# Routing for the mixture of experts moved into the cross-attention iterations and the first expert slots

## The diff under test

The routing loses its own stage. Batches 0 to 7 are routed in cross iterations 14 to 17 (`route_cross_tensor`, `route_cross_vector`, `route_cross_scalar`), normalised and split low on GpSimd; batches 8 to 15 in expert slots 2 to 13, one batch per slot, on VectorE, with TensorE's part between the up and down products of the slot. For this the first 17 slots are unrolled instead of 3. The layer norm comes in two halves of 8 batches. The weights of a group are stored as they come, the up product of pair 0 starts in the last cross iteration, and the first loads of weights wait for two groups instead of four. At the end of self-attention the closing turns and products of the last batch are set among the cross maxima of batch 1, which use three banks instead of two, and two of the four fills with ones go from VectorE to GpSimd. Tiles are placed anew so that what lives at the same time does not overlap.

```diff
--- before.py
+++ after.py
...
@@ -26,7 +26,7 @@
 LD_COMP = 16 * 10
 LD_ATTN = 16 * 14
 LD_CONSTS = 16 * 28
-LN_TURNS = ((0, 4), (4, 8), (8, 16), (0, 8), (8, 16), (0, 16))
+LN_TURNS = ((0, 4), (4, 8), (8, 16), (0, 8), (8, 16), (0, 8), (8, 16))
...
@@ -737,7 +740,7 @@
                 last.then_inc(S("out_done"), 1)
 
             pe.wait_ge(S("ld_attn"), LD_ATTN)
-            for b in BATCHES:
+            for b in range(-1, B):
...
@@ -750,11 +753,6 @@
                         query_transposes(pe, b + 1)
                     if u == 2 and n:
                         block_scores(b + 1)
-                    if b == B and u == 0:
-                        cross_shift_transposes(pe, 0)
-                    if b == B and u in (0, 2, 5, 9):
-                        for m in {0: (0, 1), 2: (2, 3), 5: (4, 5), 9: (6, 7)}[u]:
-                            cross_max_scores(pe, 1, m)
                     if u == 3:
                         if q:
                             values(b, 0)
@@ -798,6 +796,18 @@
                             pv_transposes(b, WINDOW)
                         if n:
                             row_transposes(b + 1)
+            values(B - 1, 5)
+            cross_shift_transposes(pe, 0)
+            cross_max_scores(pe, 1, 0)
+            pv_transposes(B - 1, FINE)
+            cross_max_scores(pe, 1, 1)
+            cross_max_scores(pe, 1, 2)
+            out_transposes(B - 1)
+            cross_max_scores(pe, 1, 3)
+            cross_max_scores(pe, 1, 4)
+            out_project(B - 1)
+            for m in range(5, XH):
+                cross_max_scores(pe, 1, m)
 
 
...
@@ -1035,17 +1045,18 @@
                 if b == -1:
                     comp_values_vector(dve)
                 if b == B:
-                    for m in range(2):
-                        cross_reduce_max(dve, 1, m)
+                    cross_reduce_max(dve, 1, 0)
                 if l:
                     add_branch(b - 1, FINE)
-                if 13 <= b < B:
-                    cross_ones(dve, b - 13)
+                if b == 13:
+                    cross_ones(dve, 0)
+                if b == B - 1:
+                    cross_ones(dve, 1)
                 if b == B - 1:
                     for m in range(4):
                         cross_reduce_max(dve, 0, m)
                 if b == B:
-                    for m in range(2, 6):
+                    for m in range(1, 5):
                         cross_reduce_max(dve, 1, m)
                 if n:
                     for m in range(4):
@@ -1071,11 +1082,8 @@
                         cross_reduce_max(dve, 0, m)
                 if q:
                     add_branch(b, WINDOW)
-                if b == B - 1:
-                    dve.wait_ge(S("cout_done"), B)
-                    cross_ones(dve, 3)
                 if b == B:
-                    for m in range(6, 8):
+                    for m in range(5, 8):
                         cross_reduce_max(dve, 1, m)
 
 
...
@@ -1226,6 +1234,8 @@
                     cross_query_low(pool, 2)
                 if 11 <= b < B - 1:
                     cross_zero_queries(pool, b - 11)
+                if b == B - 1:
+                    cross_ones_late(pool)
 
 
...
         XSCORE = [bank[0], bank[1]]
-        XMAX = [bank[2], bank[3]]
+        XMAX = [bank[2], bank[3], bank[6]]
         XPV, XT, XOUT = bank[4], bank[5], bank[7]
         MAX_ORDER = (0, 2, 1, 3)
 
...
@@ -1312,9 +1340,11 @@
                         sp.wait_ge(S(f"ld_heads{p}"), 128 * (b // 2))
                     if b >= 4:
                         sp.wait_ge(S("xscore_done"), XH * (b - 3))
-                    if b < 4:
+                    if b < 2:
                         sp.wait_ge(S("keys_zeroed"), b + 1)
                         sp.wait_ge(S("query_zeroed"), b + 1)
+                    elif b < 4:
+                        sp.wait_ge(S("query_zeroed"), b + 3)
                     load_keys(b, p, s)
                     sp.wait_ge(S(f"xq_out{p}"), 32 * (b // 2 + 1))
                     load_queries(b, p, s)
@@ -1326,13 +1356,15 @@
             if b == 0 and m == 0:
                 for n in range(2):
                     pe.wait_ge(S(f"smax_read{n}"), 4 * B)
+                pe.wait_ge(S("rows_f_kept"), B)
             if m == 0:
                 pe.wait_ge(S(f"ld_heads{b % 2}"), 128 * (b // 2 + 1))
-            if 4 * b + m // 2:
-                pe.wait_ge(S(f"xmax_read{m % 2}"), 4 * b + m // 2)
+            g = XH * b + m
+            if g >= 3:
+                pe.wait_ge(S("xmax_read"), g - 2)
             for n in range(2):
                 k = 2 * (pair % 2) + n
-                last = nc.tensor.matmul(XMAX[m % 2][:, n * D:n * D + D],
+                last = nc.tensor.matmul(XMAX[g % 3][:, n * D:n * D + D],
                                         query_x[s][0:XROWS, k, pair // 2, c * 128:c * 128 + 128],
                                         keys_x[s][0:XROWS, k, :], start=True, stop=True)
             last.then_inc(S("xmax_scored"), 1)
@@ -1343,14 +1375,13 @@
                 dve.wait_ge(S("xmaxT_done"), b - 1)
             hs = 2 * MAX_ORDER[m % 4]
             nc.vector.tensor_reduce(xmax[b % 2][:, m // 4, hs:hs + 2],
-                                    XMAX[m % 2][:].rearrange("p (h n) -> p h n", h=2),
-                                    AX, ALU.max).then_inc(S(f"xmax_read{m % 2}"), 1)
+                                    XMAX[(XH * b + m) % 3][:].rearrange("p (h n) -> p h n", h=2),
+                                    AX, ALU.max).then_inc(S("xmax_read"), 1)
 
         def cross_shift_transposes(pe, b):
             if b == 0:
                 pe.wait_ge(S("cout_kept"), B)
-            for n in range(2):
-                pe.wait_ge(S(f"xmax_read{n}"), 4 * b + 4)
+            pe.wait_ge(S("xmax_read"), XH * b + XH)
             if b >= 2:
                 pe.wait_ge(S("xvalue_ready"), b - 1)
             for c in range(2):
...
@@ -1393,6 +1424,12 @@
             pool.wait_ge(S("rawT_done"), (5, 9, 13, 16)[s])
             nc.gpsimd.memset(query_x[s][:].bitcast(F32), 0.0).then_inc(S("query_zeroed"), 1)
 
+        def cross_ones_late(pool):
+            pool.wait_ge(S("cout_done"), B)
+            nc.gpsimd.memset(keys_x[2][:].bitcast(F32), 1.0).then_inc(S("query_zeroed"), 1)
+            pool.wait_ge(S("pv_done"), 6 * B - 5)
+            nc.gpsimd.memset(keys_x[3][:].bitcast(F32), 1.0).then_inc(S("query_zeroed"), 1)
+
         def cross_ones(dve, s):
             nc.vector.memset(keys_x[s][:].bitcast(F32), 1.0).then_inc(S("keys_zeroed"), 1)
...
@@ -1448,9 +1489,12 @@
                 last.then_inc(S("xturned"), 1)
 
             pe.wait_ge(S("prob_ready"), UNITS * B)
-            pe.wait_ge(S("pv_kept"), 2 * B)
-            pe.wait_ge(S("attn_added"), B)
+            pe.wait_ge(S("ld_cross"), 16)
             for i in range(B + 2):
+                if i == B + 1:
+                    pe.wait_ge(S("x_lo_ready"), 2 * ROUTED)
+                    moe_up(pe, 0, 0, 0, 0)
+                    route_turn_weights(pe, 1)
                 for u in range(XH):
                     if i < B:
                         score(i, u)
@@ -1466,6 +1510,7 @@
                         ctx_transposes(i)
                     if u == 6 and 0 <= i - 2 < B:
                         turn_back(i - 2)
+                    route_cross_tensor(pe, i, u)
 
 
...
@@ -1503,6 +1548,8 @@
                         keep_values(i)
                     if u == 6 and 0 <= i - 1 < B:
                         keep_pv(i - 1)
+                    route_cross_scalar(act, i, u)
+            route_keep_weights(act, 1)
 
 
...
@@ -1535,6 +1584,11 @@
                     ln_open(dve, 5)
                 if i == 2:
                     ln_close(dve, 5)
+                if i == 10:
+                    nc.vector.memset(combine[:], 0.0)
+                    ln_open(dve, 6)
+                if i == 11:
+                    ln_close(dve, 6)
                 for u in range(XH):
                     if i + 2 < B:
                         cross_reduce_max(dve, i + 2, u)
@@ -1544,6 +1598,7 @@
                         residual(i - 2)
                     if u == 7 and 0 <= i - 2 < B:
                         next_stats(i - 2)
+                    route_cross_vector(dve, i, u)
 
 
...
@@ -1551,28 +1606,19 @@
                 cross_query(pool, b)
                 cross_query_low(pool, b - 1)
             cross_query_low(pool, B - 1)
+            for r in range(2 * ROUTED):
+                route_normal_pool(pool, r)
+                if r:
+                    route_low_pool(pool, r - 1)
+            route_low_pool(pool, 2 * ROUTED - 1)
 
 
 
 
         phase_memory()
-        xn4 = sb("xn4", [128, ROUTED, D])
-        xn4T = sb("xn4T", [128, ROUTED, D])
-        logits = sb("logits", [128, ROUTED, E + 1])
-        top = sb("top", [128, ROUTED, 8])
...
@@ -1591,6 +1635,160 @@
         NPASS = NT // PASS
         LAST, SHARED = NPASS * PAIRS - 1, PAIRS - 1
         assert NPASS == 2 and PAIRS % 2 == 1
+        FIRST = 17
```

(296 more changed lines are left out.)

161 lines of the change are left out of this document (13 added, 148 removed).

## The program it belongs to

```python
x = x + attention(layernorm(x), ...)              # compressed, selected and window branch, gated
x = x + cross_attention(layernorm(x), ctx, ctx)   # 8 heads, softmax over 256 features of the context
x = x + ffn(layernorm(x), ...)

def ffn(x, ...):
    shared_out = silu(x @ shared_gate_w) * (x @ shared_up_w) @ shared_down_w
    probs = softmax(x @ gate_w)                    # 64 experts
    topk_w, topk_idx = top_k(probs, 8)
    topk_w = topk_w / sum(topk_w)
    combine = zeros((T, 64)).at[arange(T)[:, None], topk_idx].add(topk_w)
    for gw, uw, dw, c in experts:
        hdn = silu(x @ gw) * (x @ uw)
        out += c[:, None] * (hdn @ dw)
    return out + sigmoid(x @ shared_expert_gate_w) * shared_out
```

## The kernel as it stood

| what | value |
|---|---|
| median of three runs | 1173.27 us |
| the profiled execution's own time | 1177.35 us |
| its span in the trace | 1175.6 us |
| busy: TensorE, its weight loads | 1092.7 us, 894.8 us |
| busy: VectorE, ScalarE, GpSimd | 615.7 us, 550.6 us, 618.8 us |
| mean granted TensorE clock, share of full | 0.957 |

### One profiled run, no edit

How to read it: one execution, slowest core, us unless ns; L and a number is a source line. 1 busy time by engine, 2 the same in 40 slices (tenths; PEclk the granted TensorE clock), 3 DMA queues, 4 the chain that set the end, 5 groups by cost and what they waited for, 6 DMA issues and landing times.

```text
span 1175.6 us, 22718 instructions
## 1 busy us (share of the span) xinstructions
PE 1092.7 (93%) x7480; PEld 894.8 (76%) x7480; DVE 615.7 (52%) x1405; ACT 550.6 (47%) x1174; POOL 618.8 (53%) x755
## 2 busy tenths in 40 slices
PE   5979999999999889999668999999999999999997
PEld 4757777677677666776457888888888888888886
DVE  7755677777876767886652333333334333333333
ACT  2426666666666536777343333333334333333332
POOL 4775656656587402210006666666666666666664
PEclk9969999999999988999759999999999999999999
DMA  5201111111101135663005343434345334444342
GB/s 131 64 1 28 29 32 38 33 38 30 40 24 46 42 68 122 159 155 65 14 30 142 95 124 98 120 101 118 104 115 145 111 110 109 114 105 114 105 119 65
DMA packets 75062, 96.98 MB, mean 82 GB/s; under 512 B 20508, under 2 KB 55964, under 8 KB 74988
## 3 DMA queue, kind: packets, MB, share of 16 engines
q1 hardware_dynamic: 74988, 96.05, 31.4%
HBM read 82.73 MB, written 13.12 MB: 82 GB/s over the span
## 4 chain that ended last, share of the span: by engine, by line
PE 58%; DVE 3%; ACT 1%; issue 1%; DMA 1%; POOL 1%; DVEq 0%; POOLq 0%; SPq 0%; ACTq 0%
PE bank L1713 29%; PE bank L1725 16%; PE bank L1407 3%; PE bank L1335 3%; PE bank L1430 3%; DVE xmax L1345 1%; PE bank L1441 1%; ACT probs L1477 0%; DMA comb<-combine_scratch 0%; PE bank L1706 0%; PE bank L1673 0%; POOL hidden L1962 0%; PE bank L1681 0%; PE bank L1447 0%; PE bank L1691 0%
## 5 line engine op out<-in xcount | busy, mean ns | idle before, releaser
L1962 POOL TENSOR_TENSOR hidden<-act_u,comb 128x512 f32<-128x512 f32 x132 | 216.5, 1640 | 250.5 <-DVE act_u L1930 135.1
L1930 DVE TENSOR_TENSOR act_u<-act_g,bank 128x512 f32<-128x512 f32 x128 | 88.1, 688 | 372.2 <-PE bank L1713 246.4
L1839 ACT ACTIVATE act_g<-bank 128x512 f32<-128x512 f32 x132 | 79.0, 598 | 334.9 <-PE bank L1713 334.9
L1713 PE MATMUL bank<-x_hi,up_hi 128*128 128x512 f32 x512 | 201.9, 394 | 3.3 <-POOL up_lo L1968 3.3
L1713 PE MATMUL bank<-x_lo,up_hi 128*128 128x512 f32 x512 | 201.2, 393 | 0.0
L1713 PE MATMUL bank<-x_hi,up_lo 128*128 128x512 f32 x512 | 199.7, 390 | 0.0
L861 ACT ACTIVATE probs<-bank 128x512 f32<-128x512 f32 x192 | 114.1, 604 | 87.0 <-PE bank L680 49.1
L1725 PE MATMUL bank<-down_hi,h_hi 128*128 128x256 f32 x528 | 150.0, 284 | 3.9 <-POOL down_lo L1972 3.9
L1725 PE MATMUL bank<-down_hi,h_lo 128*128 128x256 f32 x528 | 150.1, 284 | 0.0
L1725 PE MATMUL bank<-down_lo,h_hi 128*128 128x256 f32 x528 | 150.0, 284 | 0.0
L1713 PEld LDWEIGHTS bank<-x_hi,up_hi 128*128 128x128 f32 x512 | 97.1, 190 | 20.9 <-POOL up_lo L1968 4.0
(11 more groups left out here) (263 smaller groups left out, 2211.4 us busy)
## 6 DMA issues: line engine op xcount, KB each, us to landing
comb<-combine_scratch SPq DMA_DIRECT2D x132, 256.0 KB, 3.8
up_in<-in_w_up SPq DMA_DIRECT2D x66, 256.0 KB, 3.6
down_in<-in_w_down SPq DMA_DIRECT2D x66, 128.0 KB, 3.8
keys_x<-key_rows_x SPq DMA_DIRECT2D x32, 192.0 KB, 3.3
ctx_in<-in_ctx SPq DMA_DIRECT2D x32, 128.0 KB, 2.1
key_rows_x<-ctx_hi SPq DMA_DIRECT2D x256, 16.0 KB, 1.5
query_x<-xq_rows_hi SPq DMA_DIRECT2D x64, 64.0 KB, 3.2
key_rows_x<-ctx_lo SPq DMA_DIRECT2D x128, 16.0 KB, 1.5
```

What stands on the lines that cost most here:

```text
L1713: last = nc.tensor.matmul(out[:], wp[p][:, c, s, :], xp[:, c, t:t + 512], start=k == 0, stop=k == 5)
L1839: nc.scalar.activation(act_g[h][:], GATE[h][:], ACT.Silu).then_inc(S(f"gated{h}"), 1)
L1930: ins = nc.vector.tensor_tensor(act_u[h][:], act_g[h][:], UP[h][:], ALU.mult)
L1962: nc.gpsimd.tensor_tensor(hidden[h][:], act_u[h][:], comb[p][:, 512 * h:512 * h + 512], ALU.mult)\
```

## On the chip

New time over old: 0.9875, so faster.

| what | before | after |
|---|---|---|
| median of the runs | 1174.26 us (1171.6 to 1177.17) | 1159.92 us (1158.03 to 1160.83) |
| ratio to before | | 0.9875, 95% interval 0.9847 to 0.9903 |
| span of the profiled execution | 1175.6 us | 1158.3 us |

The change makes the kernel 14.3 us faster; 1151 were forecast, with a range up to 1161. The two profiled executions differ by 17.2 us, because the one of before was a few us above its median.

What follows compares the result with a forecast made beforehand. The prediction took a serial chain, from the cross stage's last residual to the first steady expert matmuls, as the bound where the change acts. Sum: 1173.3 - 32 + 12.5 - 2.5 = 1151 us, 8 times in 10 between 1141 and 1161.

Steps and rivals of the forecast that it cites:

- The steady slots start 32 us earlier: First steady expert matmuls: start near 591 us instead of 622.81, as batches 0 to 7 are routed in cross iterations 14 to 17.
- The routing weights of batch 7: End of routing in the cross stage: last weights at about 577 us, with iteration 16's splits, choices and normalisation on VectorE.
- The way from there to the steady slots: After batch 7's weights: turn, store, two loads and weighing take 12 us, SyncE's wait for the last residual adds about 2.
- 12.5 us given back in the slots: Routing batches 8 to 15 in expert slots: 5 us transposes and logits, 1 us turns of weights, 6.5 us bank waits.
- The work on TensorE: Routing slots: two transposes and logits per batch, about 0.63 us at full clock, 5 us for eight batches.
- The wait: Routing slots: gate bank reuse waits for VectorE to keep the logits, some 0.8 us in each of eight slots, 6.5 us.
- The way to the other side: VectorE's added work holds sixteen unrolled slots by 2.3 us each, cross iterations by 5 us: about 1180 us; slower given 0.02.
- 2.5 us from the closing of self-attention: End of self-attention: turns set among maxima and the ones fill moved to GpSimd gain about 2.5 us.
- 34.5 - 12.5: Whole kernel: gains of 32 us (steady slots earlier) and 2.5 us (attention closing), less 12.5 us given back in the slots.

## Looking back

### Why the prediction was right, and which of its terms were not

**The outcome.** Faster was forecast, 1151 us in a range of 1141 to 1161; 1159.9 was measured, inside the range but at its edge. The direction held. That the sum stayed inside its range is partly luck: its faults cancel in part.

**What made the kernel faster.** The measured gain of 14.3 us hangs on a part that the prediction passed over: the score maxima of the cross stage have three banks of TensorE's accumulator memory instead of two. With only the two banks put back the kernel took 1171.3 us instead of 1159.9. With the order of the closing turns put back as well it took 1174.7, as much as before the change (ratio 1.0002, 0.9984 to 1.002). With only the order put back it took 1161.4, a difference of 1.5 us and less than the uncertainty. The headline of the change, routing moved off the serial chain, comes out even without that bank and that order. No run has the bank and the order without the moved routing, so what they give by themselves is read from the traces below and not measured.

**How the third bank works.** In the traces of the two-bank kernel and the changed one it pays in three places.

- At the seam between self-attention and cross-attention, the time from the last exponential of self-attention to the first of cross-attention is 10.9 us with two banks (419.67 to 430.55) and 8.0 with three (419.14 to 427.15; 8.0 too in three more kernels with three banks and this order).
- An ordinary cross iteration takes 7.75 us and 7.60, just under 2 us over the stage.
- Twice VectorE turns from the maxima to the closing of a layer norm. The iteration at the first place takes 10.99 us with two banks and 7.99 with three; the two iterations at the second place take 9.12 + 11.90 = 21.0 and 7.59 + 8.79 = 16.4.

From the last exponential of self-attention to cross iteration 14 it makes 12.0 us in the traces (127.8 against 115.8), beside 11.4 in the timing. At the second place TensorE waited 2.31 us for VectorE with two banks, and the stretch behind was run at 0.59 of the clock; with three it waited 0.81 us and the clock stayed at 1.00. The second closing is new: it is the first half of the last layer norm, which the change itself put into iteration 11. So the third bank in part repairs what the moved routing would have cost. The Trainium skill, "TensorE: Matmul & The Clock Gate", section "A second HAM failure mode: psum-queue depth-cycling", describes another kernel in which TensorE idles briefly between groups of matmuls while it cycles through banks, and the clock swings between its two levels. The traces here agree at the two closings: a stretch at the lower clock behind either in both changed kernels with two banks (behind the first in the kernel before, too), and none there in the five with three.

**"The steady slots start 32 us earlier."** This forecast of what the moved routing saves was about 5 us too large in its own right, and too small in total. The steady slots start 42.7 us earlier (580.15 against 622.81). Cross iteration 14, where the moved routing begins, already starts 15.2 us earlier; the rest, some 26 to 27 us, is what the routing and its shortened end give, against 32 forecast. The routing weights of batch 7, the last that the first experts wait for, were put at 577 us and stood at 562.42; take the 15.2 us off 577 and the forecast of this step holds. The way from there to the steady slots took 17.7 us, not 14: TensorE took the up product of pair 0 first, the turn of the weights came 4.0 us behind them at 566.42, and their store also waited for the last residual at 568.74.

**"12.5 us given back in the slots."** This price of routing batches 8 to 15 inside the expert slots was too small. With no routing in the slots the kernel took 1141.1 us, 18.8 less (17.3 by the starts of the slots in the traces). The work on TensorE was sized well: 0.63 us per batch forecast, 0.69 found. The wait was named rightly: the next up product needs the bank that VectorE has yet to copy the logits out of. It was put at 0.8 us per slot, for which no row was named. It was 1.36: with the logits copied right behind the gating, ahead of two other operations of VectorE, the kernel took 1149.7 us, 10.2 less, and the routing slot 9.13 us instead of 10.49. The way to the other side that the prediction named, all sixteen unrolled slots longer by 2.3 us each, came half true: eight slots were 2.1 us longer than before (10.49 against 8.36).

**"2.5 us from the closing of self-attention."** This is the term that failed: order and banks, with the clock around them, are worth 14.8 us, and 11.4 of it is the third bank. The prediction read one stretch at the seam, 430 to 440 us with TensorE busy 7.47 of 10 us at 0.52 of the clock, and put the gain on the order of the turns and on the fills with ones. It did not ask what the third bank does in the stage behind, where in fourteen iterations TensorE could run only two results ahead of VectorE. The fills of the changed kernel were put back in no run; what they are worth is not shown.

**What the sum lacked.** The slots behind the routing take 8.44 us instead of 8.36, some 4.5 us over 52 of them. Two exponentials of the gate, one slot apart, in the timeline of the kernel before:

```profile
941.60 0.60 ACT L1839 ACTIVATE act_g<-bank 128x512 f32<-128x512 f32 x1 [2.77 <-PE bank L1713]
...
949.96 0.60 ACT L1839 ACTIVATE act_g<-bank 128x512 f32<-128x512 f32 x1 [2.77 <-PE bank L1713]
```

And two in the timeline of the kernel after:

```profile
922.38 0.60 ACT L2001 ACTIVATE act_g<-bank 128x512 f32<-128x512 f32 x1 [2.82 <-PE bank L1885]
...
930.82 0.60 ACT L2001 ACTIVATE act_g<-bank 128x512 f32<-128x512 f32 x1 [2.80 <-PE bank L1885]
```

TensorE has no wait in it; in such a slot the 512-column matmuls follow each other after 233 ns instead of 229 on average, 24 of them in a slot. The change placed all tiles anew, but with the expert tiles 32 bytes further on the slot was the same, so the cause stays open.

**Together**, by the traces: slot 1 is 41.4 us early. Of this, 4.6 us stand at the last exponential of self-attention already (419.14 against 423.70 us); three more kernels with the same code up to there have it at 421.42 to 423.86, so the change is not shown to be their cause. 10.7 us come from there to cross iteration 14 (126.43 us before, 115.77 after), from the bank and the closing; 26.2 come from the moved routing. Then 19.8 go between the starts of slots 1 and 13 and 4.5 behind them, and 17.1 are left at the last slot. So with the third bank in place, what the change does outside the closing and the bank nets about 2 us (26.2 - 19.8 - 4.5); with two banks the layer norm half in iteration 11 takes that and more (21.0 us for two iterations instead of 16.4). The forecast of a gain of 22 us stood on 34.5 - 12.5. It stayed in reach of the measured 14.3 because a gain missed (the bank) and losses missed (in the routing slots and behind them) partly cancel.

### What to carry to other kernels

Work moved off a serial chain into a stage that is bound by TensorE was paid twice here, as work (0.69 us per batch) and as the wait that its reuse of a bank brings (1.36 us); put the copy that frees the bank first in the other engine's order, which alone was worth 10.2 us here. Where TensorE writes and VectorE reduces in turn, count the results that TensorE may run ahead against the longest other work that VectorE does in between: here 2.7 us of small operations cost 5.5 us with two banks (two iterations of 21.0 us together, where ordinary ones take 15.5), through TensorE's waits (1.10 and 2.31 us) and the lower clock behind them, and 1.2 us with three. And in a change of several parts, price the inconspicuous one too: put back alone, it may be the whole gain.

### What the runs showed of the hardware

A wait of 2.31 us on TensorE was followed by a stretch at 0.59 of the clock with two banks for the maxima, and by one at 0.57 in a second changed kernel with two banks; at the same place, with three banks, waits of 0.79 to 0.81 us in five kernels left it at 1.00. The length of the wait alone does not decide it: a wait of 1.39 us early in the cross stage was followed by a full clock in the kernel after (1.00 from 432 to 436 us), and the same wait by 0.69 (434 to 438 us) in the kernel with the expert tiles 32 bytes further on.

At the lower clock the 512-column matmuls followed each other after 0.43 us (starts at 562.51 and 562.94 in the kernel after). That is the figure that the Trainium skill gives for the 1.2 GHz level ("TensorE: Matmul & The Clock Gate", section "Wait — 56ns, not 53.3ns?"). At the upper level that section has 215.7 ns, and the traces here 229 and 233 on average. What sets it is open: the slot was 8.44 us with and without the routing, and 8.36 only in the kernel before.
